# Layer 2's keys made in two batches ahead of it, its experts' first product in rounded float32 parts, one weight buffer, and results loaded in quarters

### What does this kernel compute?

```python
x = x + attention_l(layernorm(x), ctx, ctx)       # l = 0..3
x = x + experts_l(layernorm(x))

# layer 2, attention: HEADS 16, HK = HV = 64
qh = (q @ Wq + bq).reshape(B, S, HEADS, HK).transpose(0, 2, 1, 3)
kh = (k @ Wk + bk).reshape(B, S, HEADS, HK).transpose(0, 2, 1, 3)
vh = (v @ Wv + bv).reshape(B, S, HEADS, HV).transpose(0, 2, 1, 3)
attn = softmax(einsum('bhqd,bhkd->bhqk', qh, kh) / sqrt(HK))
out = merge(einsum('bhqk,bhkd->bhqd', attn, vh)) @ Wu + bu

# layer 2, experts: E = 8, two per token, D = 128, hidden 512
logits = x @ router_w + router_b
gating = softmax(where(in top 2, logits, -1e30))
h = relu(einsum('td,edh->eth', x, w1) + b1[:, None, :])
y = einsum('eth,ehd->etd', h, w2) + b2[:, None, :]
out = einsum('etd,te->td', y, gating)
```

### What was edited?

- Layer 2's keys for all tokens are made in 16 matmuls of 512 columns into a buffer of their own (kt2): eight after layer 1's routing, ahead of its experts, and eight behind these experts. ScalarE and VectorE share the copies out of PSUM, and the steps of layer 2's attention make no keys any more; their queries stand directly behind the scores.
- In layer 2's experts the input and the first matrix are each split into a rounded part (hi) and a remainder (lo) of type float32r, and the product is the sum of three float32r matmuls, hi x hi, hi x lo and lo x hi. The weights are split during layer 2's attention: ScalarE writes the hi part into the buffer v2, GpSimd subtracts. The inputs are split per tile: ScalarE makes hi, VectorE lo.
- The first bias is no longer added by a matmul: four small matmuls once gather it per tile, and ScalarE adds it with the ReLU, in four activations of 128 x 128 per tile, while it copies the transposed hidden values. The second bias is added by two float32r matmuls in place of a float32 one.
- One weight buffer is left, and each layer's weights are loaded behind the layer before.
- The result rows are loaded and added in four quarters.
- Layer 0's product of factors (gate_factors) is moved behind its routing, and the clearing of v2 for layer 3 behind layer 2's experts.

```diff
--- before.py
+++ after.py
...
@@ -121,7 +124,8 @@
         km_small = km[:, :, :].rearrange("p b n -> p (b n)").rearrange("p (r n) -> p r n", r=4)
-        kt2 = km[:, 0, :].rearrange("p (j b k) -> p j b k", j=8, b=2)
+
+        kt2 = sb("kt2", [P, 8, N])
         v2_both = sb("v2", [P, 2 * T * 8 * 32])
@@ -145,9 +149,13 @@
         dest_i = sb("dest_i", [P, NT], I32)
-        WB = [sb(f"WB{u}", [P, E * max(PW[u], PW[u + 2])]) for u in range(2)]
+        WB = sb("WB", [P, E * max(PW)])
         b2w = sb("b2w", [E, BIAS])
-        pick2 = sb("pick2", [P, NT])
+        b2h, b2l = sb("b2h", [E, D], F32R), sb("b2l", [E, D], F32R)
+        pick2 = sb("pick2", [P, NT], F32R)
+        b1T = sb("b1T", [P, 4, NT])
+
+        whi2 = v2_both[:, :].bitcast(F32R).rearrange("p (e n) -> p e n", e=E)
         hb = sb("hb", [P, 2, 512])
         zero = hb[:, :, :].rearrange("p r n -> p (r n)")[:, 0:ROWS // P * XW // 13]
...
@@ -271,16 +282,15 @@
             sp.dma_start(b2w[:, :], bias2).then_inc(s["load_bias"], 16)
             def load_weights(l):
-                W = WB[l % 2][:, 0:E * PW[l]].rearrange("p (e n) -> p e n", e=E)
+                W = WB[:, 0:E * PW[l]].rearrange("p (e n) -> p e n", e=E)
                 for e in range(E):
-                    sp.dma_start(W[:, e, MADE[l]:PW[l]], packs[l][e, :, :]).then_inc(s[f"w{l % 2}_loaded"], 16)
+                    sp.dma_start(W[:, e, MADE[l]:PW[l]], packs[l][e, :, :]).then_inc(s["w_loaded"], 16)
             load_weights(0)
             sp.wait_ge(s["zeros_ready"], 2)
             sp.dma_start(xs.rearrange("(p r) c -> p (r c)", p=P).rearrange("p (a n) -> p a n", a=13),
                          zero.unsqueeze(1).to_broadcast([P, 13, ROWS // P * XW // 13])
                          ).then_inc(s["xs_zeroed"], 16)
-            load_weights(1)
             sp.wait_ge(s["wba_done"], E // 2)
             sp.dma_start(wid[:, :], wide).then_inc(s["load_wide"], 16)
             for l in range(LAYERS):
@@ -295,13 +305,13 @@
                     sp.dma_start(xt[r][:, :], xs[bass.ds(at, P), :]).then_inc(tile_loaded[r], 16)
                 for r in range(YR):
                     sp.wait_ge(y_sent[r], 16 * used(YR, l + 1, r))
-                for h in range(2):
-                    half = slice(h * T // 2, (h + 1) * T // 2)
-                    sp.dma_start(yb[:, half, :, :].rearrange("p t k d -> p (t k d)"),
-                                 ys.rearrange("(p h n) d -> p h (n d)", p=P, h=2)[:, h, :]
+                for h in range(4):
+                    part = slice(h * T // 4, (h + 1) * T // 4)
+                    sp.dma_start(yb[:, part, :, :].rearrange("p t k d -> p (t k d)"),
+                                 ys.rearrange("(p h n) d -> p h (n d)", p=P, h=4)[:, h, :]
                                  ).then_inc(yb_loaded[h], 16)
-                if l + 2 < LAYERS:
-                    load_weights(l + 2)
+                if l + 1 < LAYERS:
+                    load_weights(l + 1)
             for h in range(2):
                 tiles = slice(h * T // 2, (h + 1) * T // 2)
                 sp.wait_ge(s["x_ready"], LAYERS * T - (1 - h) * T // 2)
@@ -344,8 +354,9 @@
                 else:
                     pool.wait_ge(s["x_ready"], 2 * T)
-
-                    pool.memset(v2_both[:, 0:2 * T * 4 * 32], 0.0).then_inc(s["zeros_ready"], 1)
+                    pool.wait_ge(s["b2h_ready"], 1)
+                    pool.tensor_tensor(b2l[:, :], b2w[:, HIDDEN[2]:BIAS], b2h[:, :].bitcast(F32), ALU.subtract
+                                       ).then_inc(s["b2l_ready"], 1)
                 pool.wait_ge(s["xn_ready"], T * (2 * l + 1))
                 a = PARAMS["bo"][0] + l * P
@@ -359,6 +370,12 @@
                         mask_keys(t)
                 if l == 0:
                     pool.wait_ge(s["xs_zeroed"], 16)
+                if l == 2:
+                    W = WB[:, 0:E * PW[2]].rearrange("p (e n) -> p e n", e=E)
+                    for e in range(E):
+                        pool.wait_ge(s["whi_ready"], e + 1)
+                        pool.tensor_tensor(W[:, e, 0:HIDDEN[2]].bitcast(F32R), W[:, e, 0:HIDDEN[2]],
+                                           whi2[:, e, :].bitcast(F32), ALU.subtract).then_inc(s["wlo_ready"], 1)
                 for g in range(GROUPS[l]):
                     pool.wait_ge(s["copy_ready"], GROUP_BASE[l] + g + 1)
                     pool.wait_ge(s["slots_ready"], GROUP_BASE[l] + g + 1)
@@ -373,6 +390,9 @@
                     pool.indirect_dma_start(
                         ys, bass.IndirectOffsetOnAxis(dest_i[:, j:j + 1], 0), yo[r][:, :], None,
                         bounds_check=2 * N - 1, oob_is_err=False).then_inc(y_sent[r], 16)
+                if l == 2:
+
+                    pool.memset(v2_both[:, 0:2 * T * 4 * 32], 0.0).then_inc(s["zeros_ready"], 1)
         @block.tensor
         def _(pe):
@@ -403,11 +423,10 @@
                 pe.wait_ge(s["load_wb"], 16)
                 pe.wait_ge(s["load_par"], 16)
-                pe.wait_ge(s["sub_done"], T)
-                pe.wait_ge(s["pt_ready"], 2 * T)
+                pe.wait_ge(s["ssq_ready"], T)
                 a = PARAMS["wan"][0]
                 for e in range(E):
-                    mm = pe.matmul(psN[e // 2][:, (e % 2) * 256:(e % 2 + 1) * 256],
+                    mm = pe.matmul(PS[:, e // 2, (e % 2) * 256:(e % 2 + 1) * 256],
                                    par[:, a + e // 2 * P:a + (e // 2 + 1) * P], wb8[:, e, :], start=True, stop=True)
                     if e % 2:
                         mm.then_inc(s["wba_done"], 1)
@@ -527,35 +546,35 @@
                     pe.wait_ge(s["mbias_ready"], 1)
                 steps(body)
+            def wide_keys(part):
+
+                pe.wait_ge(s["load_wide"], 16)
+                for i in range(8 * part, 8 * part + 8):
+                    j, h = i // 2, i % 2
+                    if i % 8 >= 6:
+                        pe.wait_ge(s["k2v_ready" if h else "k2a_ready"], j - 2)
+                    pe.matmul(PS[:, KEY_BANKS[i % 8], :], wid[:, 1024 + j * P:1024 + (j + 1) * P],
+                              cx[:, h * HALF:(h + 1) * HALF], start=True, stop=True).then_inc(s["k2_done"], 1)
+
             def wide_attention():
                 l, a0 = 2, 2 * T
-                def keys(t):
+                def queries(t):
                     for g in range(2):
-                        if later(0, t):
+
+                        if t in (1, 2):
                             pe.wait_ge(s["q2_ready"], 2 * t - 1 + g)
-                        for j in range(4 * g, 4 * g + 4):
-                            mm = pe.matmul(psKV[:, g, (j % 4) * P:(j % 4 + 1) * P].rearrange("p (b k) -> p b k", b=2),
-                                           wid[:, 1024 + j * P:1024 + (j + 1) * P],
-                                           cx[:, t * P:(t + 1) * P].rearrange("p (b k) -> p b k", b=2),
-                                           start=True, stop=True)
-                        mm.then_inc(s["k2_done"], 1)
-
-                def queries(t, v_before):
-                    for g in range(2):
-                        if v_before is None:
-                            pe.wait_ge(s["k2_ready"], 2 * t + 1 + g)
-                        else:
-                            pe.wait_ge(s["va_ready"], 2 * v_before + 1 + g)
+                        if t >= 3:
+                            pe.wait_ge(s["va_ready"], 2 * t - 5 + g)
                         for j in range(4 * g, 4 * g + 4):
                             mm = pe.matmul(psKV[:, g, (j % 4) * P:(j % 4 + 1) * P],
                                            wid[:, j * P:(j + 1) * P], tile(xnT, t), start=True, stop=True)
                         mm.then_inc(s["q2_done"], 1)
-                def values(t, k_before):
+                def values(t, q_before):
                     for b in range(2):
-                        if k_before is not None:
-                            pe.wait_ge(s["k2_ready"], 2 * k_before + 1 + b)
+                        if q_before is not None:
+                            pe.wait_ge(s["q2_ready"], 2 * q_before + 1 + b)
                         for par_ in range(2):
                             mm = pe.matmul(psKV[par_ * S:(par_ + 1) * S, b, :], cx[:, t * P + b * S:t * P + (b + 1) * S],
                                            wid[:, 2048 + par_ * 512:2048 + (par_ + 1) * 512],
@@ -564,7 +583,6 @@
                 def scores(t):
                     pe.wait_ge(s["q2_ready"], 2 * t + 2)
-                    pe.wait_ge(s["k2_ready"], 2 * t + 2)
                     pe.wait_ge(s["sub_done"], a0 + t)
                     for j in range(8):
@@ -572,7 +590,8 @@
                             for h in range(2):
                                 rows = slice(h * S, (h + 1) * S)
                                 mm = pe.matmul(psS[b * S:(b + 1) * S, h, j * S:(j + 1) * S],
-                                               qt2[rows, j, b * S:(b + 1) * S], kt2[rows, j, b, :],
```

(155 more changed lines are left out.)

20 lines of the change are left out of this document (12 added, 8 removed).

### Where does the old version spend its time?

One profiled execution on the slowest core, in us unless ns is written; L12 is line 12 of the kernel. 1 busy time (PEld: TensorE's weight loads), 2 busy tenths in 40 slices (PEclk: granted clock), 3 DMA queues, 4 the chain that ended last, 5 costly groups with the idle time before them and its releaser, 6 DMA issues. The chain is left out here.

```text
span 749.8 us, 13880 instructions
## 1 busy us (share of the span) xinstructions
PE 502.2 (67%) x4717; PEld 349.1 (47%) x4717; DVE 378.1 (50%) x1189; ACT 229.5 (31%) x483; POOL 189.2 (25%) x196
## 2 busy tenths in 40 slices
PE   4777208965872099937999882399999644530792
PEld 2455005743652068827788761145555423420461
DVE  4496703426877344445676756022222268864351
ACT  2445303643432046601433240012222322210361
POOL 4300162643104414421000005202222220025263
PEclk9699757995886589958999996559999855555797
DMA  9922012234000121150000001100100200001222
GB/s 346 353 117 111 12 48 62 64 130 167 3 2 25 39 51 54 31 196 2 2 2 3 2 1 37 47 18 27 32 23 15 61 0 1 1 15 43 63 67 96
DMA packets 27235, 44.36 MB, mean 59 GB/s; under 512 B 5186, under 2 KB 16992, under 8 KB 26784
## 3 DMA queue, kind: packets, MB, share of 16 engines
q1 hardware_dynamic: 22000, 34.46, 13.9%
q0 software_dynamic: 4992, 8.48, 3.4%
q10 hardware_dynamic: 176, 0.53, 0.3%
HBM read 30.14 MB, written 15.14 MB: 60 GB/s over the span
## 5 line engine op out<-in xcount | busy, mean ns | idle before, releaser
L373 POOL DMA_INDIRECT ys<-yo,dest_i x92 | 90.4, 983 | 186.9 <-ACT yo L1009 157.2
L367 POOL DMA_INDIRECT xs<-XM,slot_i x64 | 62.4, 974 | 264.1 <-DVE slot_i L1320 246.7
L742 PE MATMUL PS<-WB,xT 128*128 x230 | 109.0, 574 | 1.6 <-DVE xT L1384 1.6
L721 PE MATMUL PS<-con,xt 128*128 128x128 f32 x92 | 27.9, 303 | 78.7 <-DMA xt<-xs 78.7
L762 PEld LDWEIGHTS PS<-WB,hT 128*128 128x128 f32 x506 | 67.4, 193 | 26.8 <-issue 20.9
L762 PE MATMUL PS<-WB,hT 128*128 x506 | 76.8, 286 | 0.1
L996 ACT ACTIVATE gs<-PS 128x176 f32<-128x176 f32 (+2 forms) x92 | 31.1, 338 | 113.7 <-PE PS L742 113.2
L1374 DVE TENSOR_TENSOR hb<-gs,PS 128x176 f32<-128x176 f32 (+2 forms) x92 | 33.4, 363 | 59.7 <-ACT gs L996 58.8
L1382 DVE COPY gain_t<-xt 128x1 f32<-128x1 f32 x92 | 13.9, 152 | 91.0 <-PE PS L721 57.3
L1009 ACT ACTIVATE yo<-PS,gain_t 128x128 f32<-128x128 f32 x92 | 33.8, 368 | 83.5 <-PE PS L762 82.0
L1002 ACT ACTIVATE hT<-PS 128x256 f32<-128x256 f32 (+2 forms) x92 | 42.4, 461 | 37.1 <-PE PS L750 35.5
(11 more groups left out here) (179 smaller groups left out, 885.3 us busy)
## 6 DMA issues: line engine op xcount, KB each, us to landing
xt<-xs SPq DMA_DIRECT2D x92, 65.0 KB
WB<-in_pack SPq DMA_DIRECT2D x8, 544.0 KB, 15.6
xs<-hb SPq DMA_DIRECT2D x1, 4225.0 KB, 23.8
yb<-ys SPq DMA_DIRECT2D x8, 512.0 KB, 4.5
WB<-in_pack SPq DMA_DIRECT2D x8, 512.0 KB, 8.4
WB<-in_pack SPq DMA_DIRECT2D x8, 320.0 KB, 6.3
WB<-in_pack SPq DMA_DIRECT2D x8, 256.0 KB, 11.0
wid<-in_wide SPq DMA_DIRECT2D x1, 2048.0 KB, 8.0
```

Source lines behind the costliest of these rows:

```text
L367: pool.indirect_dma_start(xs, bass.IndirectOffsetOnAxis(slot_i[:, 2 * t + k:2 * t + k + 1], 0), XM[:, t, k, :], None).then_inc(s["scattere ...
L373: pool.indirect_dma_start(ys, bass.IndirectOffsetOnAxis(dest_i[:, j:j + 1], 0), yo[r][:, :], None, bounds_check=2 * N - 1, oob_is_err=Fals ...
L721: pe.transpose(psX[:, j % 2, :], xt[r][:, 0:D], c("ident")).then_inc(s["xT_done"], 1)
L742: pe.matmul(o, xT[j % 3][:, :], weights(j, b * n, (b + 1) * n), start=(l != 2), stop=True, skip_group_check=True).then_inc(s["u_done"], 1)
```

### What were the times without the change?

| | us |
|---|---|
| median of 3 runs | 744.12 |
| lowest to highest | 743.31 to 752.78 |
| the profiled execution, its own time | 751.55 |
| its span in the trace | 749.8 |
| TensorE matmul busy | 502.2 (67%) |
| TensorE weight load busy | 349.1 (47%) |
| VectorE busy | 378.1 (50%) |
| ScalarE busy | 229.5 (31%) |
| GpSimd busy | 189.2 (25%) |

### Faster or slower?

New time over old: 0.936, so faster.

The changed kernel takes 699.43 us, median of 3 runs (698.43 to 699.45), against 744.12 us (743.31 to 752.78). The ratio is 0.936, 95% interval 0.9278 to 0.9443. The profiled execution took 698.43 us, its span is 696.6 us. The profiled execution of before, 751.55 us, lies above its own median, so its trace shows 53 us of difference where the medians show 44.7.

What follows compares the result with a forecast made beforehand. TensorE was taken to set the pace of both stages of layer 2, attention and experts. From 744 us: minus 36 (experts), minus 16 (attention), plus 2 (overrun), minus 2 (quarters) gives 692 us, range 676 to 708.

Steps and rivals of the forecast that it cites:

- The experts: Layer 2's experts: bias matmul gone, three float32r products at 0.8 us; tile period falls to 2.85 us, 36 us saved together.
- way to no gain: Layer 2's experts: float32r no faster than float32, 23 tiles lose 25 us, about 753 us; chance of slower 0.03.
- ScalarE stays under TensorE: Layer 2's experts: ScalarE's six activations per tile take 2.2 us, just under TensorE's period of 2.85 us.
- The low clock in the first tiles: Layer 2's first expert tiles, run at low clock, give up about twice as much: some 6 us more.
- The attention: Layer 2's attention: seven steps each lose 2.06 us of keys, 14 us, plus 2 us where values waited for keys' copies.
- The moved keys: Keys' columns move into layer 1's scatter and the return of its results; 2 us allowed for their overrun.
- The weight loads and the splits stay hidden: Weight loads and the splitting into rounded part and remainder were to stay hidden, with no term in the sum.
- Results loaded and added in quarters in place of halves: Return of the results: the quarters were to give back about 2 us.

### Why was the prediction right, and where its terms were off?

The forecast was 692 us, 676 to 708, and measured were 699.43 us. The main cause of the gain is layer 2's experts, and in them the first bias, which no longer passes through TensorE as a matmul of 8 rows by 512 columns in float32. With layer 2's experts put back alone the kernel took 734.0 us, 34.6 of the 44.7 us between the medians. With only the float32 product put back, the bias staying in the ReLU, it took 702.63 us. The two differ by the bias matmul and what goes with it: 31.4 us. Of the 1.30 us by which their tiles differ (4.15 and 2.85), the bias matmul itself is 1.05; the product, 0.95 us when it does not follow that matmul, the second bias and a transpose make up the rest.

- **The experts, forecast 36 us: 34.6 measured.** The forecast took the bias at 1.05 us per tile, as the trace of before shows, and the three float32r products, an estimate, at 0.8 us in place of 1.05. They took 0.87 us from the first to the next operation, and a tile 2.69 us, where 2.85 was forecast and 4.15 stood before. The bias and what goes with it gave 1.30 us a tile and the split into three products 0.16, where 1.05 and 0.25 had been forecast; over 23 tiles the whole is 34 us instead of 30. The 6 us that the first tiles were to give at the low clock on top of that did not show: from the first scatter of the inputs to the last result, layer 2's experts took 34.0 us less after the change than with the old experts put back. The two misses nearly cancel, so that it is in part luck that the sum came so close. A float32r product of 512 columns follows the one before it after 0.23 us at the granted clock of 1.00, against 0.95 to 1.05 us for the float32 product, so that the forecast's way to no gain, float32r no faster than float32, is out. The Trainium skill, FP8 and Floating Point Precision, section TensorE Precision Notes, says that true FP32 takes four passes through the array, H*H, H*L, L*H and L*L; by that rule, as an estimate, the float32 product should cost four times a single pass, and 0.95 / 0.23 = 4.1 and 1.05 / 0.23 = 4.6 agree roughly. The changed kernel leaves out the fourth of these products. Its three take 0.87 us and not three times 0.23, since the first stands 0.31 us and the last 0.33 us before what follows, and so the split itself brings only 0.16 us a tile, some 3 us in all.
- **ScalarE stays under TensorE: held.** One rounding, four ReLU pieces and one weighing keep ScalarE busy for 1.8 us of a 2.69 us tile, and TensorE is busy for 15.00 of 15 us in a window of these experts.
- **The low clock in the first tiles, forecast 6 us: belongs only in part to the change.** In the trace of before TensorE ran at the granted clock 0.50, which is 1.2 GHz, for 24 us after the first tile of layer 2's experts, though it was busy without a gap from 481 to 503 us; with the old experts put back for 12 us; after the change, and in the three other runs with the bias in the ReLU, for 7.5 to 9.4 us. The same matmuls can thus see a long or a short stretch; whether the bias matmul lengthens it as well is not shown. Layer 1's attention shows it without any change of code in its steps: it took 53.1, 49.9, 53.1, 49.7, 52.1 and 49.8 us in six traces, and the difference is the clock after one idle gap of 2.68 us. Before, from TensorE's timeline (L447 scores, L470 transposes):

```profile
183.09 1.16 PE L447 MATMUL PS<-km,xnT 32*64 32x256 f32 x16 [2.68 <-POOL km L333]
...
184.51 1.97 PE L470 MATMUL PS<-con,probs 128*128 128x128 f32 x8
...
190.54 1.97 PE L470 MATMUL PS<-con,probs 128*128 128x128 f32 x8
```

  and after (L466, L489):

```profile
182.81 0.69 PE L466 MATMUL PS<-km,xnT 32*64 32x256 f32 x16 [2.68 <-POOL km L343]
...
183.81 1.09 PE L489 MATMUL PS<-con,probs 128*128 128x128 f32 x8
...
187.59 1.09 PE L489 MATMUL PS<-con,probs 128*128 128x128 f32 x8
```

  The same eight transposes take 1.97 us in one and 1.09 in the other, after the same gap. The Trainium skill, TensorE: Matmul & The Clock Gate, section What's actually happening, says that the slow state is the default and that activity releases it. The traces agree as far as the 0.50 after idle stretches goes; they also show that the moment of release differs between executions. Such stretches account for the 7 us by which the profiled execution of before exceeds its median: 3.3 us in layer 1's attention, and 4.4 us from layer 2's first scatter to its first result, 52.82 us against 48.39 with the same experts put back into the changed kernel. No faster execution of the kernel before left a trace, so that this is argued and not shown; but in its seven executions beside the experiments the time follows the mean granted clock, from 743.84 us at 0.806 to 752.05 us at 0.792.
- **The attention, forecast 14 us for the keys and 2 for waits: 10.8 in the stage, 8.7 in the kernel.** This term was mis-sized. Each step was to lose the keys' 2.06 us. The plain steps lost 11.79 - 10.59 = 1.2 us, because TensorE now waits 0.75 us in each of them for ScalarE's copy of the values. The wait that was forecast at 2 us was there, in one step: before, TensorE's values waited for VectorE's copy of the keys in the step in which VectorE also makes the norm of the first four tiles. From TensorE's timeline before:

```profile
420.07 2.54 PE L560 MATMUL PS<-wid,cx 128*64 128x512 f32 x8 [2.33 <-DVE km L1178]
```

  What the forecast did not price is the order: the next tile's queries stand directly behind the scores and no longer behind the values. With the keys ahead but the queries where they stood before, the stage took 102.57 us of 104.25 with the keys in the steps, and the kernel 707.82 us against 708.15, so that putting back the queries' place alone costs 8.4 us and putting back keys and place together 8.7. The keys made ahead thus gave next to nothing without the new place; the new place with the keys still in the steps was not run, so that the 8.7 us belong to the two together. The queries' early place pays around the step with the norm: the last two intervals from one tile's softmax to the next one's fell from 15.58 and 12.78 us to 11.86 and 10.11, and went back to 14.28 and 13.69 when the queries were put back. There VectorE waited 3.38 us for the late queries before it went on to the norm, and in the next step TensorE stood idle for 3.89 us and went on at the granted clock 0.50.
- **The moved keys, forecast 2 us of overrun: 2.04 measured**, all of it from the second batch, and partly for another reason: without it the stretch from the last result of layer 1 to the start of layer 2's attention is 21.19 instead of 23.23 us. Only 0.89 us of this is VectorE, held up by the keys' copies; the other 1.15 us come with the clock: TensorE stands idle for 9.93 us ahead and then runs the first queries at the granted clock 0.50. Before the change the stretch took 23.56 us, there too with TensorE at 0.50 nearly to its end. The first batch fits into the scatter: the stretch from layer 1's first scatter to its first result is 41.05 us after, 40.70 before.
- **The weight loads and the splits stay hidden: held.** With one weight buffer the stretch from the first scatter to the first result grew by 0.35 us in layer 1 and from 37.37 to 37.91 us in layer 3, and layer 2's attention took 93.41 us with the splits and 93.21 with the old experts put back.
- **Results loaded and added in quarters in place of halves, forecast 2 us: nothing.** From the last result scatter of layer 3 to the end it took 11.69 us in halves and 11.97 in quarters, and 11.74 to 12.05 in the other four runs with quarters. From the last result to the next layer's bias add it took 20.78 us before and 20.85 after in layer 0, 16.43 and 18.22 in layer 2. This term was wrong. A first quarter does land early: with the keys put back, layer 1's first add began 5.29 us after the last scatter in place of 6.28. But from that add to the norm's aggregation VectorE took 5.63 us in place of 4.72, in twice as many instructions of half the size.

The terms that runs isolated, 34.6 and 8.7 us, make 43.3 of 44.7 us; by the ratios to the kernel before, which ran beside each, 33 and 8 of 48 us. No run undid the quarters, the single weight buffer or the moved product of factors alone. The forecast was 7 us too low: against it the attention, its overrun taken off, fell short by some 5 us, the quarters by 2 and the experts by 1, while 1 us of the gain belongs to no part that was put back.

### What carries over to other kernels?

A bias added by a matmul can cost TensorE as much as the product it precedes, however few rows it has, here 1.05 us for 8 rows and as much for 128: where TensorE sets the pace, put it into an activation that is there anyway, here a ReLU that waits for the transposed values. When work is taken out of a pipelined step, price the step by the wait that comes next and not by the work removed, and look at the irregular steps, in which one engine has extra work: the order of independent matmuls there can decide whether taking work out gives anything at all. Idle time that moved work leaves behind can be paid for again in the clock. Compare traces stage by stage before a difference of whole spans is put down to a change, since the same stage here differed by 3 us through the clock alone.

### What did the runs show of the hardware?

- Float32r on TensorE appears as one record, 0.23 us from one to the next for 128 x 512 at clock 1.00, and about 0.42 us at 0.50. Float32 appears as two, 0.95 to 1.05 and 1.9 to 2.0 us together, with 8 rows as with 128.
- The time at clock 0.50 after the start of layer 2's experts was 24 and 12 us in two traces with the same mix of matmuls, and 7.5 to 9.4 us in four without the bias matmul. After the same idle gap of 2.68 us in layer 1's attention the clock had fallen in three of six traces.
- Seven executions of one kernel, 743.84 to 752.05 us, stand in the order of their mean granted clock, 0.806 to 0.792.
- GpSimd's subtraction of 128 x 512 with float32r output took 1.32 us in the mean, eight times, and hid behind the attention (93.41 us with it, 93.21 in a run without it).
